# Graph attention with a routed mixture of experts: routed rows transposed on the matmul engine, scores two steps ahead, gathers without shared buffers

## Chip, cores and metric

One core of one Trainium2 chip runs the kernel in one launch. The metric is the device time of a run in microseconds. TensorE is called PE, VectorE DVE, ScalarE ACT, GpSimd POOL and SyncE SP, as in the profile.

## The reference

The kernel computes one layer on 4096 nodes with 128 features: attention over a dense adjacency matrix with cosine scores, then a feed-forward part with the best 2 of 8 experts.

```python
x = x + gnn(layernorm(x), adj)
    Qn, Kn = cos_normalize(f @ Wq.T), cos_normalize(f @ Wk.T)
    att = softmax(where(adj > 0, Kn @ Qn.T, NEG), axis=1)      # 4096 x 4096
    prop = att @ f ;  rows without an edge keep f
    return 0.5 * prop + 0.5 * f
x = x + ffn(layernorm(x))
    w = softmax over the top 2 of (x @ Wg + bg + bias)
    y_e = relu(x @ W1[e] + b1[e]) @ W2[e] + b2[e]              # 128 -> 256 -> 128
    return sum over the 2 chosen experts of w_e * y_e
```

## The kernel before

All products of full-precision values are made of three half-precision matmuls: high part times high part, high times low, low times high. So each operand exists as a high part (float16) and a low part.

**Lead-in.** The first 70 us normalise x, make the unit vectors Kn and Qn and transpose them into `kqh` and `kql`.

**Attention steps.** The 4096 output rows are cut into C = 8 chunks of 512 rows, and each chunk into S = 16 steps of 256 source nodes: 128 steps, counted by `n`, with chunk `c` and place `p` in it. `scores` (PE) adds the mask and the products into the PSUM tile `ps_s`, two buffers of 128x1024. `exps` (ACT, L562 and L564) makes the exponent `e_f` and its high part `e_h`; `low` (DVE, L1018) the low part `e_l`; `attend` (PE, L734 to L738) multiplies with the features and sums over the chunk in `ps_o`. In step n PE computes the scores of step n + 2 and attends step n, while ACT and DVE work on step n + 1. `convert` (DVE, L946) turns the adjacency numbers of step n + 4 into a mask. SP loads the adjacency in quarters of a chunk of 2 MB into two buffers (L358). At the end of a chunk `finish` divides by the sum.

**Routing.** In the next chunk's steps the finished chunk gets its second layer norm, transposes (place 4), gate (6), ranks (7), weights (9). Chunks are put in groups (0, 1), (2, 3), (4, 5) and (6). At place 10 after a group, PE counts how many rows each expert gets (`count`), and at place 11 DVE computes in one block, `route`, where each row goes (`idx`), which expert owns each tile of 128 rows (`owner`) and the weights (`gw`). POOL then scatters the rows into DRAM, sorted by expert (`scatter`, L483, 16 indirect DMAs of 128 rows), into memory that SP had cleared in four DMAs (L388).

**Routed tiles.** Groups have 23, 23, 23 and 15 tiles, 84 in all. A table gives the step of each: tile 0 in step 53, and from there on one per step except at places that use the bank `ps_z` for something else; tile 23 in step 85; from step 117 on two per step; the last 20 one by one in steps 128 to 147 behind the attention, the tail. SP loads four tiles at once, transposed by the DMA (`load_rows`, L367), three steps ahead. PE's `hidden` (L748 to L758) loads the owner into a register and multiplies with that expert's first matrix, ACT applies the bias and relu (L574), DVE splits into high and low (L1025, L1027), and PE's `project` (L769 to L776) follows one step later. DVE copies four tiles' results out of PSUM (L1035), SP stores them, POOL gathers them back (`gather`, L498) and DVE adds them to the output with their weights (`mix`, L1043), two buffers in turn.

**Dense end.** The last chunk isn't routed: all 8 experts are computed for it, and six of the 14 mixes run between them.

All engines run in order. The order of the work is written out in one loop over n for each engine, and semaphores connect them.

## Time and profile before

| what | value |
|---|---|
| median of 3 runs | 649.96 us (649.25 to 651.3) |
| profiled execution | 650.57 us, its span 648.6 us |
| mean granted clock of PE | 0.942 |
| PE, DVE, ACT, POOL busy | 88%, 76%, 59%, 31% |
| from 100 to 500 us | PE 95 to 99% busy, clock 1.00 |
| from 550 to 600 us | PE 39.05 of 50 us busy, clock 0.66 |

The span goes from the first to the last instruction; a run is some 2 us longer. In the timeline a row gives the start, the duration and, in brackets, how long the engine stood idle before it and which instruction ended that. The durations of PE's matmuls overlap; how fast they follow each other is read from their starts. A clock of 1.00 is 2.4 GHz, 0.5 is 1.2 GHz. Some matmul records are missing.

### The profile page before, as it was taken

The numbers are of one execution on the slowest core, as the hardware profiler recorded it, in microseconds if no ns is written. First come the engines' busy times: TensorE is split into PE (matmuls) and PEld (weight loads), VectorE is DVE, ScalarE is ACT, GpSimd is POOL, SyncE is SP. The second block draws the span as 40 slices with busy tenths as digits, with TensorE's granted clock in tenths as the row PEclk, the third lists the DMA queues.
The fourth block names the chain that finished last, engine by engine and source line by source line (L and its number), as shares of the span: only waits on it lengthen the run. The fifth ranks groups of instructions, "written<-read, shape, count | busy, mean of one in ns | idle before, by whom it ended". The sixth has DMA issues, their size and how long they took to land.

```text
span 648.6 us, 17704 instructions
## 1 busy us (share of the span) xinstructions
PE 569.1 (88%) x6566; PEld 432.4 (67%) x6663; DVE 490.3 (76%) x1133; ACT 385.2 (59%) x533; POOL 199.5 (31%) x186
## 2 busy tenths in 40 slices
PE   2466869999999899999999999999999988787972
PEld 2344557777777677777777777777777767565542
DVE  6989647787678867868788778887888786655574
ACT  2567657666666566666666567666665645232670
POOL 4777000011001274000106574101074636022063
PEclk9779899999999999999999999999999998855797
DMA  9700893455345276564545675645376532432322
GB/s 255 273 1 2 258 341 133 144 196 183 132 138 203 100 262 176 151 164 148 163 160 180 197 209 145 185 156 185 109 255 217 95 71 62 64 72 69 94 58 74
DMA packets 75459, 98.58 MB, mean 152 GB/s; under 512 B 25688, under 2 KB 56688, under 8 KB 75376
## 3 DMA queue, kind: packets, MB, share of 16 engines
q1 hardware_dynamic: 69408, 87.83, 44.0%
q0 software_dynamic: 3584, 7.35, 4.0%
q10 hardware_dynamic: 2384, 2.26, 1.2%
q8 instruction: 57, 0.93, 0.6%
q14 instruction: 26, 0.21, 0.1%
HBM read 75.13 MB, written 16.78 MB: 142 GB/s over the span
## 4 chain that ended last, share of the span: by engine, by line
PE 59%; DVE 16%; issue 7%; ACT 6%; DVEq 5%; DMA 3%; POOL 2%; ACTq 0%; POOLq 0%
PE ps_o L734 7%; PE ps_s L678 7%; PE ps_o L738 7%; PE ps_o L736 7%; PE ps_s L673 6%; PE ps_s L676 6%; DVE e_l L1018 4%; PE ps_s L677 4%; PE ps_y L774 2%; POOL xt_yg L498 2%; DMA adj_in<-in_adj_dram 2%; ACT e_f L562 2%; ACT e_h L564 2%; PE ps_y L769 2%; PE ps_z L756 1%
## 5 line engine op out<-in xcount | busy, mean ns | idle before, releaser
L1018 DVE TENSOR_TENSOR e_l<-e_f,e_h 128x1024 bf16<-128x1024 f32 x128 | 158.5, 1239 | 72.7 <-ACT e_h L564 72.5
L562 ACT ACTIVATE e_f<-ps_s 128x1024 f32<-128x1024 f32 x128 | 131.0, 1023 | 117.8 <-PE ps_o L738 75.7
L734 PE MATMUL ps_o<-xa,e_h 128*128 128x129 f16 x1024 | 183.1, 223 | 7.4 <-DVE e_l L1018 7.3
L738 PE MATMUL ps_o<-xa,e_l 128*128 128x129 f16 x1024 | 183.1, 222 | 0.0
L736 PE MATMUL ps_o<-xl,e_h 128*128 128x128 bf16 x1024 | 182.8, 221 | 0.0
L564 ACT ACTIVATE e_h<-e_f 128x1024 f16<-128x1024 f32 x128 | 135.3, 1057 | 4.1
L734 PEld LDWEIGHTS ps_o<-xa,e_h 128*128 128x128 f16 x1024 | 100.8, 98 | 17.4 <-DVE e_l L1018 9.5
L736 PEld LDWEIGHTS ps_o<-xl,e_h 128*128 128x128 f16 x1024 | 101.4, 99 | 5.4
L673 PE MATMUL ps_s<-mask_i,noedge 128*128 128x128 bf16 x1024 | 99.7, 220 | 2.4 <-ACT kqh L544 2.4
L678 PE MATMUL ps_s<-kqh,kql 128*128 128x512 f16 x256 | 97.4, 380 | 4.9
L738 PEld LDWEIGHTS ps_o<-xa,e_l 128*128 128x128 bf16 x1024 | 100.9, 99 | 0.0
L946 DVE TENSOR_SCALAR noedge<-adj_in 128x1024 bf16<-128x1024 int32 x128 | 92.8, 726 | 9.5 <-DMA adj_in<-in_adj_dram 7.1
L676 PE MATMUL ps_s<-kqh 128*128 128x512 f16 x256 | 97.7, 382 | 0.0
L673 PEld LDWEIGHTS ps_s<-mask_i,noedge 128*128 128x128 bf16 x1024 | 73.6, 98 | 33.4 <-ACT kqh L544 2.6
L483 POOL DMA_INDIRECT xs_rows<-w_in,idx x56 | 65.8, 1175 | 97.0 <-issue 97.0
L498 POOL DMA_INDIRECT xt_yg<-ys_rows,idx x56 | 60.8, 1085 | 71.3 <-DVEq L1046 46.5
L459 POOL TENSOR_TENSOR rstd<-veps,half 128x4 f32<-128x4 f32 x8 | 10.2, 1280 | 214.8 <-DVE veps L1083 214.8
L574 ACT ACTIVATE w_in<-ps_z,b1c 128x128 f32<-128x128 f32 x128 | 40.0, 363 | 51.2 <-PE ps_z L758 50.9
L677 PE MATMUL ps_s<-kql,kqh 128*128 128x512 bf16 x163 | 62.3, 382 | 0.0
L678 PEld LDWEIGHTS ps_s<-kqh,kql 128*128 128x128 bf16 x256 | 25.1, 98 | 30.5 <-issue 0.6
L1025 DVE CAST w_in<-w_in 128x256 f16<-128x256 f32 x84 | 25.5, 304 | 23.8 <-ACT w_in L574 19.5
L1027 DVE TENSOR_TENSOR w_in<-w_in 128x256 bf16<-128x256 f32 x84 | 37.5, 446 | 6.3
(197 smaller groups left out, 978.8 us busy)
## 6 DMA issues: line engine op xcount, KB each, us to landing
adj_in<-in_adj_dram SPq DMA_DIRECT2D x32, 2048.0 KB, 8.9
ys_rows<-w_in SPq DMA_DIRECT2D x18, 256.0 KB, 2.6
xs_rows<-xs SPq DMA_DIRECT2D x3, 1472.0 KB, 11.7
base<-in_x_dram SPq DMA_DIRECT2D x4, 512.0 KB, 6.9
out_dram<-base SPq DMA_DIRECT2D x8, 256.0 KB
w_in<-in_L_ffn_W_dram ACTq DMA_DIRECT2D x1, 1024.0 KB, 9.5
xs_rows<-xs SPq DMA_DIRECT2D x1, 960.0 KB, 12.2
xs_rows<-w_in,idx POOLq DMA_INDIRECT x56
```

Of the source, the lines that this page charges most:

```text
L498: nc.gpsimd.indirect_dma_start(out=yg[:, v % 2, i, k, :], out_offset=None, in_=ys_d[g], in_offset=bass.IndirectOffsetOnAxis(ap=idx[:, k, t ...
L562: A.activation(e_f[:, u], ps_s[:, u], ACT.Exp, scale=SC).then_inc(e_ok, 1)
L564: A.activation(e_h[:, u], e_f[:, u], ACT.Copy).then_inc(eh_ok, 1)
L673: M.matmul(o[:, s * P:(s + 1) * P], noedge[:, bass.ds(n & (RING - 1), 1), s, b * P:(b + 1) * P].rearrange("p a j -> p (a j)"), mask_i[:], ...
L676: M.matmul(o, kqh[:, 1, j], kqh[:, 0, ch], start=False, stop=False, skip_group_check=True)
L677: M.matmul(o, kqh[:, 1, j], kql[:, 0, ch], start=False, stop=False, skip_group_check=True)
L678: mm = M.matmul(o, kql[:, 1, j], kqh[:, 0, ch], start=False, stop=True, skip_group_check=True)
L734: M.matmul(ps_o[:, s, 0:D + 1], e_h[:, u, w], tile(xa, j), start=False, stop=False, skip_group_check=True)
L736: M.matmul(ps_o[:, s, 0:D], e_h[:, u, w], tile(xl, j), start=False, stop=False, skip_group_check=True)
L738: mm = M.matmul(ps_o[:, s, 0:D + 1], e_l[:, u, w], tile(xa, j), start=False, stop=True, skip_group_check=True)
L946: V.tensor_scalar(noedge[:, bass.ds(n & (RING - 1), 1)].rearrange("p a s j -> p (a s) j"), adj_in[:, b, :, q * SW:(q + 1) * SW], 0, None, ...
L1018: V.tensor_tensor(e_l[:, u], e_f[:, u], e_h[:, u], ALU.subtract).then_inc(el_ok, 1)
```

## The change

- **Rows.** The routed rows are loaded as they lie (`dma_start` of four tiles, two buffers) and transposed on PE, high and low part of a tile, one step before its `hidden` (two in the tail), at the end of the step (`turn_rows`). ACT copies each turned tile out of a PSUM bank of its own, `ps_t`.
- **Scores.** `ps_s` is three banks of 512 columns instead of two tiles of 1024, the exponent is two instructions, and `e_h` and `e_l` have three buffers. ACT and DVE work two steps ahead of `attend`. In DVE's step the subtraction and the tiles' splitting come last.
- **Routed tiles.** The owner is loaded ahead of both tiles of a step, and the two hidden tiles of a step go into the two halves of `ps_z` one behind the other. In the tail `hidden` rotates over three banks and `project` comes two steps later.
- **Routing** is cut into four parts, at places 11 to 14: bases, slots (`idx`, which the scatter waits for), owners, weights.
- **Clears** are 22 DMAs, one per step from step 0 on, and the third adjacency quarter is issued ahead of them.
- **Gathers** of the last six units go into six buffers of their own in the adjacency buffer, without waiting for mixes; the mixes begin at expert 0.

```diff
+    LAG = 2
+    ER = 3
+    RP = 2
+    V_TAIL, V_ALL = FIRST_NT[2] // UNIT, sum(NT) // UNIT
...
+    def turned_at(n):
+
+        return [m for m in range(M_T) if STEP_OF[m] - (1 if STEP_OF[m] <= C * S else 2) == n]
...
+    def projected(n):
+
+        return [m for m in range(M_T) if STEP_OF[m] + (1 if STEP_OF[m] < C * S - 1 else LAG) == n]
...
-        ps_s = ps("ps_s", [P, 2, PAIR * CH], F32)
+        ps_s = ps("ps_s", [P, 3, CH], F32)
...
+        ps_t = ps("ps_t", [P, CH], F32)
...
-        z_tail = [ps_s[:, 1, 0:CH], ps_s[:, 1, CH:2 * CH]]
...
+        z_tail = [ps_s[:, b, :] for b in range(3)]
...
-                if j >= PT:
-                    sp.wait_ge(z_ps, PIECE_OF.index(j - PT + 1))
-                sp.dma_start_transpose(out=xs[:, j % PT, :, 0:n * P],
-                                       in_=xs_d[g][k * P:(k + n) * P, :]).then_inc(xs_in[j % PT], 16)
+                if j >= RP:
+                    sp.wait_ge(turned, PIECE_OF.index(j - RP + 1))
+                sp.dma_start(xs[:, j % RP, 0:n, :],
+                             xs_d[g][k * P:(k + n) * P, :].rearrange("(t p) d -> p t d", p=P)).then_inc(xs_in[j % RP], 16)
...
-            sp.wait_ge(k2_set, 4)
-            for g in range(len(GROUPS)):
-                sp.dma_start(xs_d[g].rearrange("(t p) d -> p t d", p=P),
-                             xs[:, 0, 0:1, 0:2 * D].broadcast_to([P, TILES[g], 2 * D])).then_inc(cleared, 16)
...
+                if n == 0:
+                    sp.wait_ge(k2_set, 4)
+                if 0 <= n < N_P:
+                    clear_rows(n)
...
-                pool.wait_ge(idx_ok, g + 1)
-                pool.wait_ge(cleared, 16 * len(GROUPS))
+                pool.wait_ge(rows_ok, g + 1)
+                pool.wait_ge(cleared, 16 * N_P)
...
-                    if v >= 2:
+                    if 2 <= v < V_TAIL:
                         pool.wait_ge(mixed, v - 1)
...
+                if n >= 2:
+                    act.wait_ge(el_ok, n - 1)
+                if n >= ER:
+                    act.wait_ge(pv, n - ER + 1)
+                for b in range(PAIR):
+                    v = PAIR * n + b
+                    act.wait_ge(s_ps, v + 1)
+                    A.activation(e_f[:, n % 2, b * CH:(b + 1) * CH], ps_s[:, v % 3, :], ACT.Exp, scale=SC).then_inc(e_ok, 1)
...
+                A.activation(xs_t[:, m % PT], xt_ps2[:, m % PT], ACT.Copy).then_inc(turned_ok, 1)
...
+                    if v >= 3:
+                        pe.wait_ge(e_ok, v - 2)
+                    o = ps_s[:, v % 3, :]
...
+            def turn_rows(m):
+
                 j, k = PIECE_OF[m], m - PIECE_OF.index(PIECE_OF[m])
+                if k == 0:
+                    pe.wait_ge(xs_in[j % RP], 16 * (j // RP + 1))
+                pe.wait_ge(turned_ok, turned_at(TURN_OF[m])[0])
+                for h in range(2):
+                    mm = M.transpose(xt_ps2[:, m % PT, h], xs[:, j % RP, k, h * D:(h + 1) * D], ident_h[:])
+                mm.then_inc(turned, 1)
...
-                attend(n, p, u)
-                for m in tiles(n - 1):
+                attend(n, p, n % ER)
+                for m in projected(n):
                     project(m, owners[m])
...
+                for m in turned_at(n):
+                    turn_rows(m)
...
-            def route(g):
+            def route_rows(g):
...
+            def route_slots(g):
...
+            def route_tiles(g):
...
+            def route_weights(g):
...
+                if n < C * S - 2:
+                    low(n + 2)
+                for m in tiles(n):
+                    hidden(m)
...
-                if 1 <= e < 7:
-                    mix(8 + e - 1)
+                if e < V_ALL - V_TAIL:
+                    mix(V_TAIL + e)
```

PE at the step before the first routed tile, where the first rows are needed. L673 to L678 (L728 to L733 in the changed kernel) are the scores, L738 (L793) is the end of attention, L748 (L811) loads the owner. Before:

```order
L738 MATMUL ps_o<-xa,e_l 128x129
L673 MATMUL ps_s<-mask_i,noedge 128x128 [waits conv,e_ok]
L673 MATMUL ps_s<-mask_i,noedge 128x128 x3
L676 MATMUL ps_s<-kqh 128x512
L677 MATMUL ps_s<-kql,kqh 128x512
L678 MATMUL ps_s<-kqh,kql 128x512
L673 MATMUL ps_s<-mask_i,noedge 128x128 x4
L676 MATMUL ps_s<-kqh 128x512
L677 MATMUL ps_s<-kql,kqh 128x512
L678 MATMUL ps_s<-kqh,kql 128x512
L748 TENSOR_LOAD owner [waits idx_ok,h_ok,t_l]
L748 ISA x2
L756 ISA [waits xs_in0]
```

Changed:

```order
L793 MATMUL ps_o<-xa,e_l 128x129
L804 MATMUL ps_t<-ident_h,xs 128x128 [waits turned_ok,xs_in0]
L804 MATMUL ps_t<-ident_h,xs 128x128
L728 MATMUL ps_s<-mask_i,noedge 128x128 [waits e_ok,conv]
L728 MATMUL ps_s<-mask_i,noedge 128x128 x3
L731 MATMUL ps_s<-kqh 128x512
L732 MATMUL ps_s<-kql,kqh 128x512
L733 MATMUL ps_s<-kqh,kql 128x512
L728 MATMUL ps_s<-mask_i,noedge 128x128 [waits e_ok]
```

The wait for the loaded rows (`xs_in0`) has moved from behind the scores of step 53 to the end of step 52, ahead of them.

VectorE's routing of group 0. Before, in step 43 (L1175 to L1180 are the slots):

```order
L1158 TENSOR_TENSOR diff<-ps_z,by 128x64 [waits c_ps,k2_ok]
L1161 TENSOR_REDUCE used<-diff 128x8
L1163 TENSOR_TENSOR pairs<-used,below 128x64
L1165 TENSOR_REDUCE offs<-pairs 128x8
L1167 SCALAR_TENSOR_TENSOR dst_f<-offs,ps_z 128x64
L1170 TENSOR_TENSOR upto<-offs,used 128x8
L1172 TENSOR_TENSOR diff<-by,upto 1x184
L1175 SCALAR_TENSOR_TENSOR tmp_r<-rk,dst_f 128x64
L1178 TENSOR_REDUCE slot_f<-tmp_r 128x8
```

Changed, steps 43 and 44 (L1253 to L1258 are the slots):

```order
L1235 TENSOR_TENSOR diff<-ps_z,by 128x64 [waits c_ps,k2_ok]
L1238 TENSOR_REDUCE used<-diff 128x8
L1240 TENSOR_TENSOR pairs<-used,below 128x64
L1242 TENSOR_REDUCE offs<-pairs 128x8
L1244 SCALAR_TENSOR_TENSOR dst_f<-offs,ps_z 128x64
L1017 TENSOR_SCALAR noedge<-adj_in 128x1024
L1092 TENSOR_TENSOR e_l<-e_f,e_h 128x1024 [waits pv,eh_ok]
L1017 TENSOR_SCALAR noedge<-adj_in 128x1024 [waits adj_in0]
L1253 SCALAR_TENSOR_TENSOR tmp_r<-rk,dst_f 128x64
L1256 TENSOR_REDUCE slot_f<-tmp_r 128x8
L1253 SCALAR_TENSOR_TENSOR tmp_r<-rk,dst_f 128x64
L1256 TENSOR_REDUCE slot_f<-tmp_r 128x8
```

A conversion, the subtraction with its waits and another conversion now stand between the bases and the slots.

## Rows read from the trace of the kernel before

**Rows 1.** The page: busy us (share of the span), instructions.
```profile
PE 569.1 (88%) x6566; PEld 432.4 (67%) x6663; DVE 490.3 (76%) x1133; ACT 385.2 (59%) x533; POOL 199.5 (31%) x186
```

**Rows 2.** Timeline (start us, us, engine, line, operation, [idle before <-releaser]), ScalarE and VectorE, steps 43 to 47.
```profile
219.59 0.20 DVE L1175 SCALAR_TENSOR_TENSOR tmp_r<-rk,dst_f 128x64 f32<-128x64 f32 x1
...
226.21 1.03 ACT L562 ACTIVATE e_f<-ps_s 128x1024 f32<-128x1024 f32 x1 [2.90 <-PE ps_o L738]
...
229.32 1.02 ACT L562 ACTIVATE e_f<-ps_s 128x1024 f32<-128x1024 f32 x1 [0.99 <-PE ps_o L738]
```

**Rows 3.** Timeline, ScalarE, two steps with one routed tile each.
```profile
279.35 1.02 ACT L562 ACTIVATE e_f<-ps_s 128x1024 f32<-128x1024 f32 x1 [0.69 <-DVE e_l L1018]
...
283.38 1.03 ACT L562 ACTIVATE e_f<-ps_s 128x1024 f32<-128x1024 f32 x1 [0.69 <-DVE e_l L1018]
```

**Rows 4.** Groups of instructions: line engine op names shapes xcount | busy us, mean ns | idle before.
```profile
L564 ACT ACTIVATE e_h<-e_f 128x1024 f16<-128x1024 f32 x128 | 135.3, 1057 | 4.1
L562 ACT ACTIVATE e_f<-ps_s 128x1024 f32<-128x1024 f32 x128 | 131.0, 1023 | 117.8 <-PE ps_o L738 75.7 <-DVE e_l L1018 29.1 <-issue 12.9
...
L574 ACT ACTIVATE w_in<-ps_z,b1c 128x128 f32<-128x128 f32 x128 | 40.0, 363 | 51.2 <-PE ps_z L758 50.9
...
L590 ACT ACTIVATE kqh<-ps_z 128x512 f16<-128x512 f32 x8 | 4.8, 597 | 2.8 <-PE ps_z L828 2.3
```

**Rows 5.** Timeline, PE, transposes of the lead-in.
```profile
56.11 0.22 PE L701 MATMUL ps_y<-ident_h,e_h 128*128 128x128 f16 x1
56.16 0.22 PE L702 MATMUL ps_s<-ident_b,e_l 128*128 128x128 bf16 x1
```

**Rows 6.** Timeline around the clears: SyncE's queue, ScalarE, VectorE.
```profile
65.50 14.81 SPq L388 DMA_DIRECT2D xs_rows<-xs  x4
...
88.65 1.02 ACT L562 ACTIVATE e_f<-ps_s 128x1024 f32<-128x1024 f32 x1 [0.47 <-issue]
...
93.69 0.69 DVE L946 TENSOR_SCALAR noedge<-adj_in 128x1024 bf16<-128x1024 int32 x1 [7.13 <-DMA adj_in<-in_adj_dram]
...
98.43 1.02 ACT L562 ACTIVATE e_f<-ps_s 128x1024 f32<-128x1024 f32 x1 [7.15 <-DVE e_l L1018]
```

**Rows 7.** DMA issues: names, queue, kind xcount, KB each, median us to landing.
```profile
adj_in<-in_adj_dram SPq DMA_DIRECT2D x32, 2048.0 KB, 8.9
ys_rows<-w_in SPq DMA_DIRECT2D x18, 256.0 KB, 2.6
...
xs<-xs_rows SPq DMA_TRANSPOSE x22, 4.9
```

**Rows 8.** Timeline, PE, steps 117 to 127.
```profile
504.50 0.22 PE L734 MATMUL ps_o<-xa,e_h 128*128 128x129 f16 x1
...
535.33 0.29 PE L756 MATMUL ps_z<-xs,w1h 128*128 128x128 f16 x1 [2.42 <-issue]
...
556.67 0.22 PE L734 MATMUL ps_o<-xa,e_h 128*128 128x129 f16 x1
```

**Rows 9.** Tail: busy time per engine, clock, DMA in one window; then PE's timeline.
```profile
559.00:583.00 24.00, 19.36 (x150) 13.38 (x149) 13.62 (x46) 7.08 (x22) 3.98 (x4) 0.58 0.32 70
...
559.23 0.22 PE L756 MATMUL ps_z<-xs,w1h 128*128 128x128 f16 x1
...
603.51 0.29 PE L756 MATMUL ps_s<-xs,w1h 128*128 128x128 f16 x1 [0.23 <-issue]
```

**Rows 10.** Dense end: timeline of GpSimd; then the waits from 606 to 649 us.
```profile
617.98 1.33 POOL L498 DMA_INDIRECT xt_yg<-ys_rows,idx  x1 [28.61 <-DVEq L1046]
...
DVE base L1043 <- DMA xt_yg<-ys_rows,idx: 5.4, 4, 1.7
```

**Rows 11.** Timeline of group 0's rows: GpSimd, SyncE's queue, PE.
```profile
222.35 1.20 POOL L483 DMA_INDIRECT xs_rows<-w_in,idx  x1 [23.93 <-issue]
...
248.43 1.33 SPq L367 DMA_TRANSPOSE xs<-xs_rows  x1
...
252.33 0.39 PE L673 MATMUL ps_s<-mask_i,noedge 128*128 128x128 bf16 x4
```

211 lines of the change are left out of this document (122 added, 89 removed).

## The prediction

> **What bounds the kernel now.** I read the page first: PE is busy 88% of a span of 648.6 us [rows 1]. That is an average over a lead-in, 128 attention steps, a tail of 20 routed tiles and a dense end, so the limit has to be read stage by stage.
>
> In the steps it is PE. ScalarE's exponents come 3.11 us apart where a step holds no routed tile (226.21 to 229.32 [rows 2]) and 4.03 us apart where it holds one (279.35 to 283.38 [rows 3]); ScalarE itself works 1.02 + 1.06 us of that, plus 2 x 0.36 for a tile [rows 4], and idles for the rest. A tile is thus worth 0.93 us of PE. Neighbouring 128-column matmuls start 0.057 us apart [rows 5], so its 13 matmuls are 0.74 us, and 0.19 us is the switch to the three-row bias matmul. A plain step is 24 attention matmuls (1.37 us) and 1.73 us of scores. Anything that only makes ScalarE or VectorE faster in this stage brings nothing, and any matmul added there is paid in full.
>
> Around that bound there are four places where PE waits for others; the timeline and the waits show them. (1) Steps 5 and 6: VectorE waits 7.13 us for an adjacency quarter that was issued behind 14.8 us of clears [rows 6]; the median one lands in 8.9 us [rows 7]. (2) Step 44: ScalarE is held 2.90 us instead of 0.99 [rows 2], because VectorE runs the whole routing as one block. (3) Steps 117 to 127, with two tiles each [rows 8]. (4) The tail and the dense end [rows 9, 10].
>
> **The change, part by part.** Times are differences to the profiled execution (span 648.6 us, 650.57 us as a run).
>
> Clears. The four clears went out at 65.5 us in one block of 14.81 us, and the third adjacency quarter behind them; VectorE got it at 93.69. The exponents at 88.65 and 98.43 are 9.78 us apart [rows 6], so 6.7 us over a plain step are lost. Now the quarter is issued first and one clear of at most four tiles follows per step. A stretch of four steps (12.4 us) then carries a quarter (8.9 us) and at most 1 MB of clears (a fifth of the old block, 3 us): it fits. **-6.7**.
>
> Routing in four steps, and scores, exponents and subtraction two steps ahead instead of one. The extra wait of step 44 goes (2.90 - 0.99 = 1.9 [rows 2]), and four smaller ones of the same kind, at the other routings and rankings, which I estimate at 0.3 each. **-3.1**. What is late next: the count shares the bank with the hidden tile, so PE still waits for the first part of the routing in three steps. VectorE reaches it later than before, since it now ends each step with the subtraction for two steps ahead. **+1.0**.
>
> Transposes on PE, two per tile. The nearest rows are the transposes of the lead-in, at 0.057 us each [rows 5]: 0.115 us per tile. In PE-bound steps all of it is paid; 46 tiles before step 117 give **+5.3**. Below, nothing speaks for less; above, a mode switch as costly as that of the bias matmul would make it 0.3 per tile, 8 us more. The Trainium skill ("VectorE: DVE Perf Modes", the three transpose paths) gives 390 ns for a 128x128 transpose on TensorE and 1309 ns for one by DMA. Paid one after another, 92 of them before step 117 would be 36 us and the change a loss; but rows 5 show transposes pipelined at 0.057 us, and the measurement decides. The copies out of PSUM are ScalarE's: 0.36 us for 128 columns, 0.60 for 512 [rows 4], so 0.4 for 256. Two exponents of 512 instead of one of 1024 cost 1.2 instead of 1.02. ScalarE's step with a tile becomes 1.2 + 1.06 + 0.62 + 0.4 = 3.3 us against 4.15 of PE: hidden. If that cover went, each tile step would pay what exceeds 4.15.
>
> **The first routed rows**, the term that the diff does not show. Before, the slots were computed in step 43 (from 219.59), the scatter started at 222.35, and the first load was issued at 248.43 [rows 11]; PE needed it in step 53, after the scores that start at 252.33. Now the slots come in step 44 and PE needs the rows at the end of step 52, to transpose them. In the old clock, with step 44's wait of 1.9 us taken out: the exponent at 229.32 marks step 46's start (229.1), so step 44 starts at 220.95 and PE is at the end of step 52 at 252.33 - 1.9 = 250.4. VectorE's subtraction of the step before ends 4.9 us after that step's start (3.8 until its half-precision operand is there, then 1.14), that is at 222.8; a conversion (0.6) and the slots (1.45) make 224.85, the scatter starts at 225.7, 3.35 us later than before, and the load is issued at 248.43 + 3.35 = 251.8. It lands 2.6 us later if it behaves as the stores of 256 KB, 4.9 if as the transposing loads [rows 7]. I take 3.0, since this is a plain copy of the same size, with the quarters' queue empty: PE waits 254.8 - 250.4 = 4.4 us. The matmul that ended the wait of 2.42 us in step 123 took 0.29 us instead of 0.22 [rows 8]: the clock had gone to its lower level. 24 attention matmuls at half rate take 1.4 us more; I add 1.3. **+5.7**, between 0 (scatter 4 us shorter) and 8. Queued behind PE's wait is everything: scores, attention, the next tile. For the groups of chunks 4 and 6 there are five tile parts more (4.6 us) between slots and need, so their rows come some 2 to 3 us early; **+0.5** for what may be left.
>
> Steps 117 to 127. From the first attention matmul at 504.50 to that at 556.67 is 52.2 us [rows 8]. With PE alone: ten steps 31.0, 16 tiles 14.9, their transposes 1.8, gate and count 0.7, less the scores that the last two steps lack (3.5) = 44.9. I add 1.4 for leftover waits: 46.3. What goes are the 2.42 us for VectorE's routing block, the half clock behind it, and the second tile's wait for the one PSUM buffer. **-5.9**.
>
> Tail. From tile 64's hidden matmul (559.23) to tile 83's (603.51) is 44.3 us [rows 9], 2.33 per tile, at a granted clock of 0.58: mostly 1.2 GHz. The chain PE, ScalarE, VectorE, PE is spread over two steps now, with three banks. Per tile PE has 15 matmuls: 1.05 us at 2.4 GHz, 1.8 at 1.2 GHz. The bounds are 1.05 and the old 2.33; I take 1.85, near PE's own work at the low clock, as the copy of every fourth tile out of PSUM still holds PE, and each tile's owner is still loaded into a register between its matmuls. 19 x (2.33 - 1.85) = **-9.1**, between -2 and -15.
>
> Dense end. GpSimd stood 28.61 us and then issued 16 gathers of 1.25 us from 617.98, each pair of buffers held by the mix before; VectorE waited 5.4 us for them in four mixes [rows 10]. With six buffers of their own all gathers are out before the mixes need them (the last group's 8 take 10 us, a third of what the end lasts from 617.98 on, and its mixes are the last two). VectorE is the bound here then. **-5.4**.
>
> Sum: -6.7 - 3.1 + 1.0 + 5.3 + 5.7 + 0.5 - 5.9 - 9.1 - 5.4 = -17.7, a span of 630.9 and 632.9 us for a run like the profiled one. The median of the runs is 0.6 below that run, hence **632.3 us**.
>
> **The rivals.**
> - The first rows are in time: what decides is the scatter, 26.1 us from its start to the load's issue [rows 11]; 4.4 us less would do. 5.7 us less: 626.6. Against it: nothing in the change shortens it.
> - The tail stays at 1.2 GHz throughout, PE at 1.8 plus 0.3 of register loads and copies, 2.1 per tile: 19 x 0.25 = 4.8 more, 637.1. For it: clock 0.58 there now. Against: a denser stream than the one at which it fell. The Trainium skill ("TensorE: Matmul & The Clock Gate", PE-mode transpose) says that transposes do not count as PE activity like other matmuls do; by that, the added ones would not help the clock, and this case gains.
> - The middle groups' rows are late too, 2 to 3 us each with the half clock behind: 637 to 638.
> - Slower than before: ScalarE becomes the bound of tile steps. It is in order, and now waits for PE's last transposes of a step before its copy. If it keeps 0.99 + 0.6 us of waits per step [rows 3, 2] on top of 3.3 of work, a tile step is 4.9 instead of 4.15; 46 such steps give 34 us, 667. It decides from 4.55 us per tile step on. Against it: those waits end with PE's work today, and with exponents two steps ahead there is none on the way back to PE.
> - The change does not remove the adjacency wait, because clears and quarters share the same DMA engines: 6.7 more, 639. Against it: the quarter is now first in the queue.
>
> **How the numbers follow.** Forecast 0.42; rows in time 0.14; slow tail 0.19; middle groups late 0.13; adjacency wait stays 0.05; slower 0.05; 0.02 for gains that cancel. The range reaches from 624.5 (rows in time, tail at 1.7) to 641 (two of the late cases with 1 to 3 us of costlier transposes); it leaves out 0.2. About 0.3% is what a measurement here can tell from none. Faster by more: 0.92; within: 0.03; slower: 0.05.
>
> **What would show it.** Right: no wait over 1 us for adjacency data; tile steps at 4.15 us; a PE wait of 3 to 6 us before the first transposes of group 0, with the load as its end; tail tiles at 1.7 to 2.0 us; no VectorE wait for gathers at the end. Wrong: ScalarE over 95% busy in tile steps, tile steps beyond 4.5 us, or a step 52 without a wait.

## The result and the profile after

The changed kernel took **647.51 us** (median of five runs, 644.94 to 648.33) against 649.96 for the kernel before: a ratio of 0.9946, 95% interval 0.9929 to 0.9964. The gain is there, but it is 2.5 us where 17.7 were forecast. The profiled run took 648.33 us, its span 646.6 us, at a mean granted clock of 0.950. Its page, busy us (share of the span) and instructions:

```profile
span 646.6 us, 18552 instructions
...
PE 582.7 (90%) x6831; PEld 442.7 (68%) x6831; DVE 491.8 (76%) x1133; ACT 431.8 (67%) x745; POOL 202.7 (31%) x186
```

Against [rows 1] PE is busier by 13.6 us and ScalarE by 46.6, and the span is 2.0 us shorter. The page can't say where the rest went. A table by stage can; it is made from the starts of the attention's first matmul of steps 0, 16, 51, 54, 116 and 127, of the hidden matmuls of tiles 64 and 83, and the end. Durations in us, forecast beside them:

| stage | before | after | change | forecast |
|---|---|---|---|---|
| steps 0 to 16 | 57.47 | 50.38 | -7.1 | -6.7 |
| 16 to 51 | 115.28 | 111.98 | -3.3 | -3.1, of which a part later |
| 51 to 54 | 10.79 | 17.10 | +6.3 | +5.9 |
| 54 to 116 | 242.82 | 251.44 | +8.6 | +5.6 |
| 116 to 127 | 55.71 | 56.97 | +1.3 | -5.9 |
| 127 to tile 64 | 3.70 | 3.62 | -0.1 | 0 |
| tile 64 to 83 (tail) | 43.14 | 39.44 | -3.7 | -9.1 |
| tile 83 to the end | 45.10 | 41.95 | -3.1 | -5.4 |

The rest, -0.9, is the lead-in, and that is no effect of the change: over the kernels below, all with the changed kernel's lead-in, the first attention started anywhere from 72.7 to 75.5 us. So single spans are compared by stages that begin after it, and totals by medians. (The forecast's +1.0 for waits is left out of the column, as it belonged to three waits in two stages. Of the +5.3 for transposes 0.2 stands in the stage 51 to 54, which has two of the tiles.)

**Step 52.** In the timeline of the changed kernel (start, duration, idle time and what ended it) the last scatter, the reciprocal deviation, the normalisation, the load of the rows, and PE's two kinds of transposes:

```profile
239.75 0.96 POOL L523 DMA_INDIRECT xs_rows<-w_in,idx  x1 [0.30 <-issue]
240.72 1.06 POOL L499 TENSOR_TENSOR rstd<-veps,half 128x4 f32<-128x4 f32 x1
241.82 1.11 DVE L1168 TENSOR_SCALAR xc<-base,mv,rstd 128x128 f32<-128x128 f32 x4 [5.13 <-POOL rstd L499]
241.99 0.37 SPq L400 DMA_DIRECT2D xs<-xs_rows  x1
...
243.11 0.63 PE L892 MATMUL ps_z<-ident,xc 128*128 128x128 f32 x4 [3.79 <-DVEq L1170]
...
245.57 0.42 PE L804 MATMUL ps_t<-ident_h,xs 128*128 128x128 f16 x2
```

PE waits 3.8 us, but at L892, the transposes of chunk 2's norm, and not at L804, the transposes of the routed rows. Read backwards: L892 needs VectorE's L1168, that needs GpSimd's L499, and L499, one instruction of 1.06 us, stands in GpSimd's queue behind all 16 scatters (from 216.40). The rows' load goes out at 241.99 and is there in time only because PE is late.

**Steps 75 and 123.** The second thing to see: PE between the last scores (L733) and the hidden matmuls (L821) in steps at whose place VectorE must first have read the bank `ps_z`:

```profile
337.28 1.22 DVE L1092 TENSOR_TENSOR e_l<-e_f,e_h 128x1024 bf16<-128x1024 f32 x1 [1.36 <-ACT e_h L612]
...
339.37 0.38 PE L733 MATMUL ps_s<-kqh,kql 128*128 128x512 f16 x1
339.60 0.22 DVE L1244 SCALAR_TENSOR_TENSOR dst_f<-offs,ps_z 128x64 f32<-128x64 f32 x1
...
340.73 0.23 PE L821 MATMUL ps_z<-w_in,w1h 128*128 128x128 f16 x1 [0.98 <-DVE dst_f L1244]
...
537.67 0.38 PE L733 MATMUL ps_s<-kqh,kql 128*128 128x512 f16 x1
538.25 0.19 DVE L1244 SCALAR_TENSOR_TENSOR dst_f<-offs,ps_z 128x32 f32<-128x32 f32 x1
...
540.29 0.23 PE L821 MATMUL ps_z<-w_in,w1h 128*128 128x128 f16 x1 [2.24 <-issue]
```

VectorE is done with the bases at 339.82 and 538.44, and PE starts at 340.73 and 540.29: 0.91 and 1.85 us later. VectorE is named as the releaser, yet it accounts for a small part. Such waits stand in steps 69, 75, 85, 101, 107, 117 and 123, with 0.46, 1.15, 1.00, 0.45, 1.15, 1.54 and 2.41 us (start to start, over the 0.21 us of the last scores matmul). Step 53 has one more, of 0.79 us.

**Tail.** Busy us of PE, PEld, DVE, ACT, POOL (and instructions), granted clock, DMA share, GB/s; then PE in two tiles:

```profile
565.00:605.00 40.00, 33.07 (x303) 26.05 (x304) 24.22 (x82) 19.57 (x59) 16.80 (x17) 0.67 0.31 84
```
```profile
594.54 0.32 PE L821 MATMUL ps_s<-w_in,w1h 128*128 128x128 f16 x1
...
596.92 0.31 PE L823 MATMUL ps_s<-w_in,w1l 128*128 128x128 f16 x1
597.76 0.28 PE L833 MATMUL ps_y<-b_p,ones 3*128 x1 [0.53 <-DVE w_in L1109]
...
598.79 0.31 PE L821 MATMUL ps_s<-w_in,w1h 128*128 128x128 f16 x1
```

A clock of 0.67 is still mostly the lower level, and between the last hidden (L823) and the first project matmul (L833) there is a gap, 0.58 us per tile in the mean (10.95 us over 19, the spacing of the matmuls taken off). The register load of the next tile's owner stands in it, but in some tiles, as in the third row here, it is VectorE's reading of the output bank (`w_in<-ps_y`, L1109) that ended it. Which of the two counts is the matter of experiments 4, 5 and 10.

### The profile page after: what moved, and what is told of

Same layout as the page of the kernel before. It is cut to its first block, busy times and chain, and to the rows that moved or that the text cites. A ratio compares the mean times of both kernels' runs of the same rounds, so it can differ in the third digit from the quotient of the medians.

```text
span 646.6 us, 18552 instructions
## 1 busy us (share of the span) xinstructions
PE 582.7 (90%) x6831; PEld 442.7 (68%) x6831; DVE 491.8 (76%) x1133; ACT 431.8 (67%) x745; POOL 202.7 (31%) x186
## 4 chain that ended last, share of the span: by engine, by line
PE 68%; DVE 9%; issue 9%; DVEq 5%; POOL 4%; ACT 3%; DMA 1%; ACTq 0%
PE ps_o L789 8%; PE ps_o L793 8%; PE ps_o L791 7%; PE ps_s L728 7%; PE ps_s L733 7%; PE ps_s L732 7%; PE ps_s L731 7%; POOL xs_rows L523 3%; PE ps_y L838 2%; PE ps_y L833 2%; PE ps_z L821 2%; PE ps_y L839 1%; PE ps_t L804 1%; PE ps_y L840 1%; DVE base L1312 1%
## 5 line engine op out<-in xcount | busy, mean ns | idle before, releaser
L610 ACT ACTIVATE e_f<-ps_s 128x512 f32<-128x512 f32 x256 | 152.4, 597 | 104.3 <-PE ps_s L733 102.7
L793 PE MATMUL ps_o<-xa,e_l 128*128 128x129 f16 x1024 | 182.6, 222 | 0.0
L728 PE MATMUL ps_s<-mask_i,noedge 128*128 128x128 bf16 x1024 | 100.0, 221 | 3.1 <-ACT kqh L586 2.4
L793 PEld LDWEIGHTS ps_o<-xa,e_l 128*128 128x128 bf16 x1024 | 100.6, 98 | 0.0
L523 POOL DMA_INDIRECT xs_rows<-w_in,idx x56 | 63.1, 1126 | 117.7 <-issue 117.7
L732 PE MATMUL ps_s<-kql,kqh 128*128 128x512 bf16 x256 | 97.9, 382 | 0.0
L733 PE MATMUL ps_s<-kqh,kql 128*128 128x512 f16 x256 | 97.9, 382 | 0.0
L728 PEld LDWEIGHTS ps_s<-mask_i,noedge 128*128 128x128 bf16 x1024 | 73.9, 98 | 34.6 <-ACT kqh L586 2.6
L1017 DVE TENSOR_SCALAR noedge<-adj_in 128x1024 bf16<-128x1024 int32 x128 | 95.4, 746 | 1.3
L499 POOL TENSOR_TENSOR rstd<-veps,half 128x4 f32<-128x4 f32 x8 | 14.8, 1850 | 203.9 <-DVE veps L1160 203.9
L619 ACT ACTIVATE w_in<-ps_t 128x256 f16<-128x256 f16 x84 | 31.1, 382 | 35.2 <-PE ps_t L804 34.7
L540 POOL DMA_INDIRECT xt_yg<-ys_rows,idx x32 | 38.4, 1201 | 27.1 <-DVEq L1123 18.8
L733 PEld LDWEIGHTS ps_s<-kqh,kql 128*128 128x128 bf16 x256 | 25.2, 98 | 30.7 <-issue 0.8
L1101 DVE TENSOR_TENSOR w_in<-w_in 128x256 bf16<-128x256 f32 x84 | 35.8, 426 | 6.3
```

Of the source, the lines that this page charges most:

```text
L523: nc.gpsimd.indirect_dma_start(out=xs_d[g], out_offset=bass.IndirectOffsetOnAxis(ap=idx[:, k, t:t + 1], axis=0), in_=x2r[:, i // SUB, i % ...
L610: A.activation(e_f[:, n % 2, b * CH:(b + 1) * CH], ps_s[:, v % 3, :], ACT.Exp, scale=SC).then_inc(e_ok, 1)
L728: M.matmul(o[:, s * P:(s + 1) * P], noedge[:, bass.ds(n & (RING - 1), 1), s, b * P:(b + 1) * P].rearrange("p a j -> p (a j)"), mask_i[:], ...
L732: M.matmul(o, kqh[:, 1, j], kql[:, 0, ch], start=False, stop=False, skip_group_check=True)
L733: M.matmul(o, kql[:, 1, j], kqh[:, 0, ch], start=False, stop=True, skip_group_check=True).then_inc(s_ps, 1)
L793: mm = M.matmul(ps_o[:, s, 0:D + 1], e_l[:, u, w], tile(xa, j), start=False, stop=True, skip_group_check=True)
```

## The experiments

All kernels but one are the changed kernel with edits; each median stands with its ratio to the kernel before, run on the same chip. Stages come from one traced run each.

**1. The deviation ahead of the scatter's end.**

```diff
 def scatter(g, then):
...
+                    if i == 6:
+                        second_rstd(then)
                     for k in range(2):
```

> The changed kernel with one edit: the reciprocal deviation of the next chunk's second layer norm (GpSimd, one instruction of 1.06 us) is issued after 12 of a scatter's 16 indirect DMAs instead of behind all of them. Theory: the PE wait of 3.96 us in step 52, the lower clock behind it, and the late subtraction of step 53 all come from that instruction, which stood behind the scatter; steps 52 and 53 took 7.53 + 6.16 us where 3.62 + 3.77 are their due. With the edit VectorE's idle time of 5.1 us before the normalisation of step 51 goes, and attend(54) comes 5 to 6.5 us earlier; the run takes 641 to 643 us. Rival (as predicted: the loaded rows decide): the load is issued only when the scatter has landed, so PE waits for the rows at the end of step 52 instead, 2 to 5 us, and the gain is under 3 us (645 to 647). The edit also delays the last four DMAs of the scatter by 1 us.

Measured 657.78 us, 1.0115 [1.0100, 1.0131]: slower. In the timeline, group 0:

```profile
235.53 1.06 POOL L499 TENSOR_TENSOR rstd<-veps,half 128x4 f32<-128x4 f32 x1
...
237.42 1.10 DVE L1171 TENSOR_SCALAR xc<-base,mv,rstd 128x128 f32<-128x128 f32 x4
...
243.35 0.37 SPq L400 DMA_DIRECT2D xs<-xs_rows  x1
...
246.21 0.39 PE L807 MATMUL ps_t<-ident_h,xs 128*128 128x128 f16 x2 [4.34 <-DMA xs<-xs_rows]
...
369.19 1.98 POOL L499 TENSOR_TENSOR rstd<-veps,half 128x4 f32<-128x4 f32 x1 [5.78 <-DVE veps L1163]
```

The deviation comes 5 us earlier and the wait at the norm's transposes is gone. In its place is the wait that was predicted: 4.34 us for the rows, whose load goes out at 243.35 and is used at 246.21. Some 0.6 us of it are the edit's own, since against step 51 the load went out that much later than in the changed kernel. Steps 51 to 54 take 17.3 us, against 17.1 without the edit. So two waits of about 4 us lay over each other. The 10 us of loss are the edit's own doing: in group 1 (last line) GpSimd reached the instruction before its statistics existed, stood 5.78 us, and held the rest of the scatter, so that PE waited 4.26 and 4.56 us for rows at the other two groups.

**2. Hidden matmuls behind the attention** in places 5, 7 and 11.

```diff
+                late = tiles(n) and (p in (TURN_X + 1, GATE + 1) or (p == COUNT + 1 and ends_group(c - 1)))
+                if late:
+                    attend(n, p, n % ER)
+                    wait_bank()
                 for m in tiles(n):
                     load_owner(m)
```

> The changed kernel with one edit: in the places 5, 7 and 11, where the hidden matmuls of a tile need the PSUM bank that VectorE must have read first, they stand behind the attention matmuls of the step instead of ahead of them. Theory: the new PE waits in steps 69, 75, 85, 101, 107, 117 and 123 (0.46, 1.15, 1.00, 0.45, 1.15, 1.54, 2.41 us) are for VectorE, which now reads the bank later because each of its steps ends with the subtraction for two steps ahead; behind 1.5 us of attention they are hidden: 7 to 8 us less before the tail, with 1.4 us of half clock in step 123 up to 9; the run takes 638 to 641 us. Rival: these waits only take up time that ScalarE or VectorE would need anyway (they are the bound of such steps), and the wait comes back before the scores or as a late subtraction: under 2 us gained.

Measured 639.4 us, 0.9835 [0.9820, 0.9850]. Stage 54 to 116 takes 246.79 instead of 251.44, 116 to 127 55.80 instead of 56.97. These two stages give 5.8 of the 8.1 us; most of the rest came at the end, where the clock was at its upper level earlier. The waits are real and can be hidden; what they consist of is left for experiment 9.

**3. Transposes by the DMA**, as before the change.

```diff
-                sp.dma_start(xs[:, j % RP, 0:n, :],
-                             xs_d[g][k * P:(k + n) * P, :].rearrange("(t p) d -> p t d", p=P)).then_inc(xs_in[j % RP], 16)
+                sp.dma_start_transpose(out=xs[:, j % RP, :, 0:n * P],
+                                       in_=xs_d[g][k * P:(k + n) * P, :]).then_inc(xs_in[j % RP], 16)
```

> The changed kernel with the routed rows transposed by the DMA as before (two buffers of four tiles, no transposes and copies on PE and ScalarE); all the rest of the change stays. Theory (transposes cost PE 0.115 us each tile in PE-bound steps and nothing else comes with them): one-tile steps go from 4.15 to 4.03 us, 46 tiles before step 117 and 18 after give 7 us, tiles in the tail run at 1.95 instead of 2.08 us each, 2.5 us more: 638 to 640 us. The rows are needed one step later, so the wait of step 52 becomes 1 to 3 us shorter if it is for rows, and stays if it is for the normalisation behind the scatter. Rival: the transposing loads take 4.9 us instead of 2 to 3, with only two buffers, and PE waits for them in the two-tile steps and the tail (a piece of four tiles lasts 8.3 us there): no gain or a loss.

Measured 640.62 us, 0.9831 [0.9814, 0.9849]. Stage 54 to 116 takes 246.85: 4.6 us less for 44 tiles, 0.105 each, two transposes of 0.052. The wait of step 52 stays at 3.96 us although the rows are needed a step later: it never was for rows.

**4. Filler in the tail.**

```diff
+                if n >= C * S + 3:
+                    filler()
                 for m in tiles(n + 1):
                     load_owner(m)
```

> The changed kernel with two matmuls more of 256 columns in each step of the tail from the fourth on, between the hidden matmuls and the register load, on data that no one reads (0.21 us at the upper clock, 0.43 at the lower). Theory: the tail takes 2.08 us per tile because PE is at the lower clock in 3 of 4 stretches and its queue runs dry at the register load; the added columns fill the dry time and hold the clock at 2.4 GHz: tiles at 1.5 to 1.7 us each, 7 to 9 us less for the 17 steps, run 638 to 641 us. Rival: the clock stays low, or the tail is bound by ScalarE and VectorE: tiles at 2.1 to 2.5 us, the run 647 to 654 us.

Measured 646.64 us, 0.9936 [0.9922, 0.9950]. The clock did what was hoped:

```profile
573.00:604.00 31.00, 24.54 (x282) 17.12 (x279) 18.28 (x57) 16.74 (x50) 15.44 (x17) 1.00 0.33 87
```

With the clock at 1.00 a tile still took 2.01 us instead of 2.08, and the 0.9 us of the median are no more than the spread of the runs. That does not make the clock worthless. Start to start, the hidden, bias and project matmuls of the 19 tiles took 17.4 us instead of 21.2, so the clock gave 3.7 us; the filler itself took 2.7 us of them, and the gap ahead of the project matmuls, filler apart, grew by 0.9. The gap does not shrink with the clock.

**5. Owners loaded four at a time, without and with the filler.**

```diff
-                    if n == C * S:
-                        load_owner(m)
+                    if (n - C * S) % 4 == 0:
+                        for i in range(m, min(m + 4, M_T)):
+                            load_owner(i)
```

> The changed kernel with one edit in the tail: PE loads the owners of four tiles into registers at once, ahead of every fourth tile's hidden matmuls, instead of one in each step between hidden and project matmuls. With the filler matmuls the clock was at its upper level through the tail and a tile still took 2.0 us: so not the clock but something else sets the tail. Theory A (the register load: PE's queue has run dry at it, 11 us of start-to-start excess between the last hidden and the first project matmul in 19 tiles, 0.58 each): three of four of these go, 1.65 to 1.8 us per tile, 5 to 8 us less, run 640 to 643 us. Theory B (the chain hidden, ScalarE, VectorE, project, and ScalarE's wait for the transposes of the same step set it): the excess only moves to another wait, 2.0 us per tile, 646 to 648 us.

> The same with the two filler matmuls of 256 columns per tail step as well. Theory A: without the dry time the clock decides what is left; with it at its upper level a tile is 0.85 us of matmuls, 0.16 for the bias matmul, 0.21 of filler and a quarter of a load: 1.3 to 1.5 us, 9 to 13 us less than the changed kernel, 635 to 639 us. Theory B: 1.9 to 2.0 us per tile whatever the clock, 645 to 648 us.

Measured 654.51 us, 1.0066 [1.0041, 1.0090], and 656.77, 1.0099 [1.0075, 1.0124]: both theories missed in both runs, the tail went from 39.4 to 45.1 and 48.0 us. The four loads ahead of a tile, in PE's timeline:

```profile
583.30 0.27 PE L804 MATMUL ps_t<-ident_h,xs 128*128 128x128 f16 x2
586.44 0.29 PE L821 MATMUL ps_s<-w_in,w1h 128*128 128x128 f16 x1 [2.87 <-issue]
```

Four loads take 3.0 us with nothing beside them, 0.75 each: they do not overlap each other. Loaded singly, each lies partly under queued matmuls. In the blocks' other three tiles, with the filler, tiles followed each other 1.26 to 1.5 us apart where the clock was at its upper level, but 2.2 us where it was still at the lower one after the 3 us of loads, or where PE waited for the output bank; so the block of loads also costs clock (0.79 over the tail with the filler, against 0.96 with the filler and single loads). The Trainium skill ("DMA: Bandwidth & Descriptors", Latency and other measured facts) gives a floor of about 600 ns for such a load and says that the compiler unrolls by four to amortise it. The size fits these rows; four in a row here cost four times 0.75 us, and the measurement decides.

**6. First tile in step 55, and both obstacles of group 0 at once.**

```diff
-        n0 = max(n0, ready)
+        n0 = max(n0 + (2 if g == 0 else 0), ready)
```

> The changed kernel with the first routed tile in step 55 instead of 53 (the group's tiles then end in step 79 or 80 instead of 78, ahead of the next group's start in step 85, so that no tile moves into the tail). Theory: both things that stood behind group 0's scatter, the reciprocal deviation for the next chunk and the loaded rows, were needed by PE 4 to 4.5 us too early; with the need for the rows 6.2 us later only the first is left, and that is needed at the end of step 52 whatever the tiles do: a wait of 3.9 us stays there, and steps 52 and 53 win 1 to 2 us at most; the run stays at 645 to 647 us. Rival: the tiles' load is what matters: 4 to 6 us less, 641 to 643 us.

> The changed kernel with both edits that did nothing for group 0 alone: the reciprocal deviation ahead of the scatter's last four DMAs (for group 0 only; done for all groups it stood waiting for its statistics in the other two and held their scatters), and the first tile in step 55. Theory: the scatter of 25 us starts one step later than before, and two things stood behind it, each of which makes PE wait some 4 us in step 52; only with both out of the way is the wait gone: steps 52 and 53 take 7.4 us instead of 13.7, 6 us less, 641 to 642 us. Rival: a third thing waits there (VectorE's subtraction or the transposes' copies): under 3 us, 645 to 647.

Measured 647.34 us, 0.9956 [0.9935, 0.9977], for the later tiles alone, and 640.99 us, 0.9861 [0.9839, 0.9884], with the deviation issued early for group 0 only. Steps 51 to 54 take 15.7 us in the first and 10.05 in the second, against 17.1. The later tiles alone leave the wait at the norm's transposes where it was (step 51 takes 7.52 us as before) and the median the same; the deviation alone only swapped one wait for the other (experiment 1, where it was moved in all groups; moved in group 0 alone and with nothing else it was not run). Together they remove 7 us there and the run is 6.5 us faster. (Two tiles fewer before step 54 are part of the 7, and come back later: 54 to 116 is 1.9 us longer.)

**7. Slots one step earlier**, directly behind the bases.

> The changed kernel with the slots computed directly behind the bases in place 11 (three parts of routing instead of four), so that each scatter starts one step earlier, as in the kernel before. Theory: group 0's scatter starts about 3 us earlier, and both the deviation and the rows with it: of 3.96 us PE wait in step 52 1 us or less is left, and the half clock behind it goes too: 3 to 5 us less, 642.5 to 644.5 us. Against it 1.45 us of VectorE work in place 11, which may make the subtraction there late: up to 0.5 us in each of three groups. Rival: the part moved makes PE wait for the subtraction as it did before (1.9 us in step 44 and at the other routings): 645 to 647.

Measured 645.76 us, 0.9935 [0.9909, 0.9961]: the theory missed. The time is that of its rival, but not by the rival's way, as steps 16 to 51 take 111.97 us as without the edit. The scatter started 2.6 us earlier against step 51, but took 25.7 us instead of 24.3, so the deviation came only 1.2 us earlier; and another wait of 2.3 us stood at the first hidden matmuls of step 53.

**8. Two parts alone in the kernel before**: clears in pieces, own buffers for the last gathers.

> The kernel before with two parts of the change, which lie 500 us apart and are read by stage: the clears in 22 pieces, one per step behind the third adjacency quarter; and six buffers of their own for the last gathers, with the mixes from expert 0 on. Theory: the clears give 6.7 us between the exponents of steps 4 and 16 and nothing is given back (attention of step 16 6.7 us earlier); the gathers give the end 3 to 5.4 us (the 5.4 us of waits go, but in the changed kernel the stretch from the last tile's hidden matmul on was only 3.1 shorter because VectorE, at 3.95 us per expert, is the bound in it): together 638 to 641 us, below the changed kernel with its 647.5. Rival: the early lead is lost later on (something with a clock of its own, the scatter or the rows, sets the middle): 643 to 647 us.

Measured 636.89 us, 0.9775 [0.9751, 0.9800]: these two parts alone are 10.6 us faster than the whole change. Steps 0 to 16 take 50.69 (6.8 less), the stages from 16 to 127 what they took before within 0.6, the tail 1.0 more, and the end 37.81 instead of 45.10: 7.3 us. VectorE's 5.4 us of waits for gathers are gone from it; the granted clock over the end was 0.91 against 0.88, so a part of the rest can be the clock's.

**9. Two statements of PE swapped.**

```diff
+                for m in tiles(n):
+                    load_owner(m)
                 if tiles(n):
                     if p == TURN_X + 1:
                         pe.wait_ge(t_l, c)
...
-                for m in tiles(n):
-                    load_owner(m)
```

> The changed kernel with two statements of PE swapped: in a step with tiles the owners are loaded into registers first, and then comes the wait for the PSUM bank that VectorE reads; so far it was the other way round. Theory A (VectorE is only 0.2 us late there, the rest of each wait is a register load of 0.9 us queued behind it, two of them in a step with two tiles): the waits at steps 75 and 107 go from 1.15 to 0.3 us, at 117 and 123 from 1.54 and 2.41 to under 0.8, and the half clock behind step 123 goes: 6 to 8 us less, 640 to 642 us. Theory B (VectorE is late): the waits stay, 646 to 648 us.

Measured 636.43 us, 0.9787 [0.9766, 0.9809], 11 us from one swap and below the 640 to 642 of theory A. Step 75 again:

```profile
338.56 0.22 DVE L1244 SCALAR_TENSOR_TENSOR dst_f<-offs,ps_z 128x64 f32<-128x64 f32 x1
...
338.94 0.23 PE L821 MATMUL ps_z<-w_in,w1h 128*128 128x128 f16 x1 [0.23 <-DVE dst_f L1244]
```

From VectorE's end to PE's start there are 0.16 us instead of 0.91. Stage 54 to 116 takes 247.44 (4.0 less), 116 to 127 52.41 (4.6 less); in step 123 1.25 us are left. In the traces 8.6 us are these two stages and 1.0 is the stage 51 to 54, whose wait in step 53 is gone too. Another 2.7 are the end, at the upper clock this time (below), and 0.9 was lost in the lead-in.

**10. The tail without reading owners, and with four owners in one number.** The first leaves out PE's reading of the owners of tiles 65 to 83 and takes fixed ones; the second packs the last group's.

```diff
+                    four[0] = pe.value_load(owner[0:1, M_T + i:M_T + i + 1], min_val=0, max_val=8 ** 4 - 1)
+                owners[m] = (four[0] >> (3 * k)) & 7
```

> The changed kernel, leaving out one thing: in the tail PE does not read the owners of tiles 65 to 83 but uses fixed ones (ScalarE still reads them). All matmuls stay. Theory A (the register load bounds the tail, it leaves 0.58 us per tile open): tiles at 1.4 to 1.55 us, the tail 10 to 12 us shorter, 636 to 638 us; the denser stream may hold the upper clock by itself. Theory B (the chain through ScalarE and VectorE bounds it): 1.95 to 2.1 us per tile, 645 to 648 us.

> The changed kernel with the owners of the last group packed in fours into one integer by VectorE (three small instructions more in its step 126), so that PE loads 4 registers instead of 15 for tiles 69 to 83 and takes each owner out by shift and mask. Theory A: 11 of 19 bubbles of 0.58 us go, less what the shifts cost: 4 to 6 us less, 641.5 to 643.5 us. Theory B: 646 to 648 us. If the shifts, which stand ahead of every weight address, cost as much as the load: 647 or more.

Measured 640.67 us, 0.9870 [0.9844, 0.9897], and 644.22, 0.9921 [0.9899, 0.9943]. Without the loads the tail takes 31.23 us, 1.64 per tile, at a clock of 0.89 with no filler:

```profile
564.00:596.00 32.00, 24.80 (x305) 20.17 (x305) 24.09 (x82) 18.64 (x60) 13.25 (x13) 0.89 0.34 94
```
```profile
576.93 0.55 DVE L1109 COPY w_in<-ps_y 128x384 f32<-128x384 f32 x1
...
577.54 0.23 PE L833 MATMUL ps_y<-b_p,ones 3*128 3x128 bf16 x1 [1.32 <-DVE w_in L1109]
```

The tail is 8.2 us shorter, but little of that is the gap in which the loads stood. From tile 64 to 83, start to start, the gaps between hidden and project matmuls add up to 9.95 us, and to 10.99 with the loads. In tiles where no wait for VectorE ends the gap it is 0.19 us instead of 0.46 (2.3 us against 6.0); in the others, every third or fourth tile, PE now comes earlier and waits longer for VectorE, mostly for the one output bank (L1109): 7.7 us against 4.9. The larger part lies in the matmuls: hidden, bias and project took 15.8 us instead of 21.2, as the clock rose from 0.67 to 0.89 with the loads gone. So 8.2 us is what the loads and the lower clock cost together; a run with neither loads nor a change of clock was not made. The packed version got back only 1.4 us of the tail: four loads and the shifts remain, and for the first five tiles nothing changed.

**11. Combinations.**

> Together: hidden matmuls behind the attention in places 5, 7 and 11 (8 us by its own run), transposes by the DMA (7 us), four owners at a time and filler in the tail, first tile in step 55. If the gains add up: 647.5 - 8 - 7 - 9 - 1 = 622 to 626 us. If ScalarE or VectorE become the bound where PE is freed, half of that is left: 630 to 635 us.

> The candidate: the changed kernel with hidden matmuls behind the attention in places 5, 7 and 11, transposes by the DMA, group 0's deviation ahead of the scatter's end and its first tile in step 55, and filler matmuls in the tail, whose owners are loaded one by one again (a block of four loads cost 3.0 us with nothing beside it, and 8 us over the tail). If the gains add up: 647.5 - 8 - 7 - 6 - 1 = 625.5, 623 to 628 us. If the DMA's transposing loads are late in the steps with two tiles: 628 to 632.

> The candidate again (623.3 us), with the owners loaded ahead of the attention matmuls in the places 5, 7 and 11 and packed in fours in the tail. Theory A: the waits of 1.60 and 2.02 us in steps 117 and 123 go, and 4 to 6 us of the tail: 614 to 618 us. Theory B: 622 to 624 us.

> The candidate of 618.1 us without the filler matmuls in the tail. With fixed owners and no filler the tail took 1.64 us per tile at a clock of 0.8 to 0.9, with packed owners and filler 1.84 us at 1.00. Theory A (the filler costs its 0.21 us per tile and the stream is dense enough by itself where three of four loads are gone): 2 to 4 us less, 614 to 616 us. Theory B (without it the clock falls to its lower level for most of the tail): 0.5 us per tile more on 1.1 us of matmuls, less the 0.21: 3 to 6 us more, 621 to 624 us.

> The change with its own transposes on PE kept, mended in the other places: owners loaded first and hidden matmuls behind the attention in places 5, 7 and 11, deviation of group 0 ahead of the scatter's end, first tile in step 55, packed owners in the tail, no filler. If the transposes cost what they cost one by one (0.105 us per tile in PE-bound steps, 7 us in all): 621 to 624 us. Rival: in the mended kernel ScalarE's copies of 0.38 us in the two-tile steps and the tail count as well: 625 to 629 us.

| kernel | median us | ratio to before |
|---|---|---|
| e8_comb | 640.14 | 0.9849 [0.9826, 0.9873] |
| e9_comb2 | 623.26 | 0.9577 [0.9555, 0.9599] |
| e15_cand | **618.06** | 0.9514 [0.9492, 0.9536] |
| e16_nofill | 622.32 | 0.9580 [0.9560, 0.9601] |
| e17_kept | 629.65 | 0.9686 [0.9668, 0.9704] |

The first missed its 622 to 626. It holds the blocks of four loads (tail 43.6 us against 36.8 in the second) and not the early deviation (steps 51 to 54 14.0 us against 10.05); with both put right the second hit. Those are 10.9 of the 16.9 us between the two medians: the traced run of the first, at 634.36, was 5.8 us below its own median, and what made its other runs longer is not known. The third is the fastest version: 29 us below the changed kernel, and just above its 614 to 618. Taking the filler out of it costs 4.3 us, theory B. In the two traces the tail has 2.5 us of that and the end 1.4, less 1.3 between step 127 and tile 64; the rest lies ahead of step 116, which the filler doesn't touch. The tail's windows of the third and fourth (columns as above):

```profile
542.00:577.00 35.00, 28.25 (x301) 19.16 (x297) 24.94 (x86) 12.58 (x40) 13.70 (x14) 0.95 0.42 88
```
```profile
543.00:581.00 38.00, 30.67 (x265) 23.49 (x263) 24.95 (x86) 13.01 (x42) 15.64 (x16) 0.64 0.41 85
```

Clock 0.95 against 0.64, 1.84 against 1.97 us per tile. With its own transposes on PE kept, the mended change takes 629.65, 7.3 us more than with the DMA's, the size of experiment 3 (6.9), though above both ranges given for that run (621 to 624, 625 to 629).

## Why the prediction was wrong, step by step

Against the forecast the table lacks 7.2 us from step 116 to 127, 5.4 in the tail, 3.0 from 54 to 116 and 2.3 at the end; the other stages are within 1 us.

- **Clears, -6.7**: right. 7.1 in the whole change, 6.8 alone.
- **VectorE's lateness, -3.1**: right in size (3.3 from step 16 to 51: 1.9 at step 43, and about 0.3 at each of four others).
- **Waits for the count's bank, +1.0**: this step failed. It counted places after a count only, which alone came to 4.7 us (steps 75, 107, 123), and took VectorE's lateness as the price. The runs show seven waits, 8.2 us, and the 0.79 of step 53: VectorE is late by 0.24 us in step 75 and 0.56 in step 123 (its end against the last scores' start plus 0.21), because its step now ends with a subtraction for two steps ahead, and behind that wait the register loads of PE begin, 0.9 us for one and 1.85 for two (rows of steps 75 and 123; experiment 9). In the kernel before the same loads stood behind the same waits, but its trace has no such stall over 0.3 us at places 5, 7 and 11 except the one of step 123 [rows 8]. That fits waits that were met when PE came to them, with the loads under the scores. A small lateness uncovers the whole load. The prediction asked who waits for VectorE, and not what is queued behind the wait on PE.
- **Transposes, +5.3**: right; 0.105 per tile (0.115 taken). The 390 ns of the Trainium skill ("VectorE: DVE Perf Modes", the three transpose paths) would have made it 36 us; the trace shows two transposes in 0.105 us of PE time when they follow other matmuls.
- **First routed rows, +5.7**: the size holds (+6.3), the releaser does not, so the size was luck. Both the rows and a deviation of 1.06 us stood behind the same scatter, and the prediction saw one. Its chain itself was right: with the deviation out of the way PE waited 4.34 us (4.4 forecast), and issue to use took 2.9 us (3.0 taken). (Of the 4.34 some 0.6 came from the edit.) The rival "rows in time", had it come true, would have gained nothing.
- **Middle groups, +0.5**: no wait for their rows is seen.
- **Steps 117 to 127, -5.9**: failed. 51.03 us instead of 46.3, and 52.17 before. The 2.42 us at step 123 that were to go stayed (2.41). The swap takes 3.2 us out (47.84), and the wait of step 117, 1.54 us, lies just ahead of this stretch; with it the stage 116 to 127 is the largest miss, +1.3 for -5.9. The 47.84 are 2.9 over PE's own 44.9: 1.25 us left at step 123, and 0.85 us at each of steps 126 and 127, which have no scores between the transposes and the hidden matmuls. There the trace names ScalarE's copy of the turned tiles as the end of the wait, a cost that the prediction took as hidden:

```profile
560.50 0.23 PE L821 MATMUL ps_z<-w_in,w1h 128*128 128x128 f16 x1 [0.69 <-ACT w_in L619]
```

Without transposes on PE (experiment 3) 0.45 and 1.18 us still pass there from the last project matmul to the first hidden one, so the copy is not all of it.
- **Tail, -9.1**: failed, 3.7 us came. A part of it was a misread row: 559.23 in [rows 9] is tile 63's matmul (it writes `ps_z`; tile 64's, into `ps_s`, starts at 560.37), so the tail before was 43.14 us or 2.27 per tile. The term that failed is the 1.85: PE's own 1.8 at the lower clock, with 0.05 for everything else. Measured 2.08, of which 0.58 is the gap ahead of the project matmuls; the other 1.50 is less than the 1.8, since the clock was at its upper level for a part of the time. So "everything else" is where it went wrong, by a factor of ten. In the gap stand the register load and, every fourth tile, the wait for the output bank; with the loads out, the bank's wait takes most of their place (experiment 10). The rival of a tail at 1.2 GHz throughout named 2.1 per tile, near what came, by luck: it had 1.8 + 0.3, and its clock of 0.5 was 0.67. With the clock at 1.00 and a filler the tile is at 2.01, so the clock alone doesn't decide either. The clock was 0.67 with the transposes on PE and 0.71 with the DMA's (experiment 3, from 559 to 597 us): the added ones did not raise it, as the rule of the Trainium skill ("TensorE: Matmul & The Clock Gate", PE-mode transpose) has it.
- **Dense end, -5.4**: the gathers alone are worth up to 7.3 (experiment 8), more than the 5.4 of waits. The change gave 4.1 of it back: projects two steps behind leave one tile more for after tile 83, and the clock stayed at its lower level. The 8 us behind tile 83 in the changed kernel, and in the one with the swap:

```profile
604.60:612.60 8.00, 7.34 (x39) 3.98 (x37) 3.27 (x7) 2.67 (x6) 0.07 (x1) 0.50 0.40 111
```
```profile
595.80:603.80 8.00, 6.97 (x64) 4.26 (x62) 3.90 (x8) 4.37 (x9) 1.16 (x1) 0.96 0.53 150
```

39 matmuls against 64 in the same time; the end takes 41.95 us in the first and 39.20 in the second. From there VectorE is the bound as forecast, 3.9 to 4.0 us per expert:

```profile
618.96 1.29 DVE L1306 TENSOR_TENSOR e_l<-e_f,e_h 128x512 bf16<-128x512 f32 x2 [0.17 <-issue]
...
622.98 1.29 DVE L1306 TENSOR_TENSOR e_l<-e_f,e_h 128x512 bf16<-128x512 f32 x2 [0.26 <-issue]
```

Why the clock rose early in some runs' ends and not in others was not isolated. The share of the 54 to 116 stage is closed: +8.6 us is 4.6 of transposes and 4.0 of loads. In the tail it stays open how much the loads cost by themselves and how much by the lower clock that went with them.

The rival that ScalarE becomes the bound has nothing for it: ScalarE is busy 67% of the span and 72% from 280 to 360 us, its copy of a turned tile takes 0.38 us (0.4 taken), and a one-tile step takes 4.15 us, as forecast.

```profile
L619 ACT ACTIVATE w_in<-ps_t 128x256 f16<-128x256 f16 x84 | 31.1, 382 | 35.2 <-PE ps_t L804 34.7
```

## What to carry to other kernels

Where an engine in order waits, list what is queued behind the wait on that same engine, register loads included: put everything that needs no waiting ahead of it. When one wait is found by its releaser, look for the next thing in the same queue that would take its place; here two waits of about 4 us lay over each other, and removing either alone gained nothing. In the tail it was the same: the wait for the output bank stood behind the register loads. Try the parts of a bundle alone: two of these gave 13.9 us, and the whole gave 2.5.

## What the runs showed of the hardware

- Loading one number from memory into a PE register costs 0.75 to 0.9 us of PE's queue. Issued behind queued 512-column matmuls it disappears (0.16 us from VectorE's end to PE's start in step 75); behind the 128-column ones of the tail the gap was 0.46 us in tiles with no wait for VectorE, and 0.19 without the load. Loads do not overlap each other (four: 3.0 us).
- Two 256-column matmuls on unused data per tile held the granted clock at 1.00 from 573 to 604 us, where it was 0.65 without them (0.95 and 0.64 in the tail of the fastest version). They were worth 4.3 us in the fastest version's median, and 0.9 us, within the spread, in the changed kernel.
- 16 indirect DMAs of 128 rows hold GpSimd's queue for 24.3 to 25.7 us, and an instruction of 1 us behind them waits as long.
